# Attention weighing in quarters of the TensorE array and the output projection in row halves, with the partial sums added on other engines

**Trace summary.** One profiled execution on the slowest core, in us unless ns is written; L12 is line 12 of the kernel. 1 busy time (PEld: TensorE's weight loads), 2 busy tenths in 40 slices (PEclk: granted clock), 3 DMA queues, 4 the chain that ended last, 5 costly groups with the idle time before them and its releaser, 6 DMA issues.

```text
span 3802.6 us, 85989 instructions
## 1 busy us (share of the span) xinstructions
PE 3754.3 (99%) x33280; PEld 2601.8 (68%) x33280; DVE 2548.9 (67%) x5124; ACT 2178.2 (57%) x3607; POOL 1315.4 (35%) x1158
## 2 busy tenths in 40 slices
PE   7999999999999999999999999999999999999998
PEld 6888888888875666666666666666666666666665
DVE  5344433433428777777777777777777777777775
ACT  3232232232317777776777677767777677767774
POOL 0000000000004544545445445454454545444544
PEclk9999999999999999999999999999999999999999
DMA  6544544445445555555555555555555555555553
GB/s 238 188 188 160 204 181 171 190 174 188 188 166 154 153 154 153 159 152 153 158 151 159 153 149 162 149 157 153 153 159 150 154 157 151 160 152 150 160 150 97
DMA packets 295022, 617.84 MB, mean 162 GB/s; under 512 B 29200, under 2 KB 61968, under 8 KB 294672
## 3 DMA queue, kind: packets, MB, share of 16 engines
q1 hardware_dynamic: 294672, 613.01, 52.3%
HBM read 411.57 MB, written 201.33 MB: 161 GB/s over the span
## 4 chain that ended last, share of the span: by engine, by line
PE 69%; DVE 0%; DMA 0%; issue 0%; ACT 0%; DVEq 0%; SPq 0%
PE o_ps L765 25%; PE s_ps L736 19%; PE t_ps L750 15%; PE y_ps L777 10%; DMA k_hl<-qk_scratch 0%; DVE probs L672 0%; DVE pT L683 0%; DVE xy L696 0%; DVE oT_lo L690 0%; DVE low L672 0%; ACT oT_hi L645 0%; DVE recip L678 0%; DVEq L60 0%; SPq L60 0%
## 5 line engine op out<-in xcount | busy, mean ns | idle before, releaser
L604 POOL TENSOR_SCALAR probs<-probs,recip 128x1024 f32<-128x1024 f32 x1024 | 1153.7, 1127 | 2458.8 <-DVE recip L678 2458.8
L672 DVE CUSTOM_DVE_ANT_0 probs<-s_ps,mask 128x1024 f32<-128x1024 f32 x1024 | 1246.6, 1217 | 59.2 <-PE s_ps L736 59.1
L630 ACT ACTIVATE probs<-probs,low 128x1024 f32<-128x1024 f32 x1024 | 1182.3, 1155 | 98.4 <-DVE low L672 98.4
L636 ACT COPY pT<-t_ps 128x512 f32<-128x512 f32 x1024 | 601.7, 588 | 659.9 <-PE t_ps L750 649.5
L765 PE MATMUL o_ps<-pT,v_sb 128*64 128x512 f32 x4096 | 963.1, 602 | 0.9 <-DVE pT L683 0.9
L683 DVE COPY pT<-t_ps 128x512 f32<-128x512 f32 x1024 | 698.2, 682 | 393.2 <-PE t_ps L750 378.2
L750 PEld LDWEIGHTS t_ps<-ident,probs 64*128 64x128 f32 x16384 | 636.9, 138 | 429.3 <-issue 364.5
L750 PE MATMUL t_ps<-ident,probs 64*128 64x64 f32 x16384 | 704.7, 225 | 10.7 <-DVE pT L683 10.6
L736 PE MATMUL s_ps<-k_hl,q_hh 64*128 64x512 f32 x4096 | 687.4, 411 | 5.5 <-PEq L94 4.2
L765 PEld LDWEIGHTS o_ps<-pT,v_sb 128*64 128x64 f32 x4096 | 260.4, 136 | 393.3 <-issue 367.6
L363 DVE SCALAR_TENSOR_TENSOR lo_out<-qk_ps,bqk,hi_out 128x1024 fp32r<-128x1024 f32 x128 | 164.4, 1284 | 434.6 <-ACT hi_out L274 434.6
(11 more groups left out here) (60 smaller groups left out, 3874.7 us busy)
## 6 DMA issues: line engine op xcount, KB each, us to landing
k_hl<-qk_scratch SPq DMA_DIRECT2D x512, 256.0 KB, 4.2
qk_scratch<-hi_out SPq DMA_DIRECT2D x128, 512.0 KB, 2.6
qk_scratch<-lo_out SPq DMA_DIRECT2D x128, 512.0 KB, 2.6
q_hh<-qk_scratch SPq DMA_DIRECT2D x256, 256.0 KB, 4.0
q_ll<-qk_scratch SPq DMA_DIRECT2D x256, 256.0 KB, 4.2
v_sb<-v_scratch SPq DMA_DIRECT2D x128, 512.0 KB, 4.9
v_scratch<-v_out SPq DMA_DIRECT2D x64, 512.0 KB, 2.9
xy<-in_x SPq DMA_DIRECT2D x128, 256.0 KB, 2.7
```

Of the source, the lines that this page charges most:

```text
L604: nc.gpsimd.tensor_scalar(probs[:, j, :], probs[:, j, :], recip[:, j:j + 1], 1.0, ALU.mult, ALU.mult).then_inc(normed, 1)
L630: nc.scalar.activation(probs[:, j, :], probs[:, j, :], ACT.Exp, bias=low[:, j:j + 1], scale=-1.0, accum_out=total[:, j:j + 1]).then_inc(ex ...
L636: nc.scalar.copy(pT[:, slot, hd, :, (2 * qt + 1) * HD:(2 * qt + 2) * HD], t_ps[1][:, :].rearrange("p (t n) -> p t n", t=T)).then_inc(kept[ ...
L672: nc.vector.tensor_tensor_reduce(probs[:, j, :], s_ps[k % 2][:, :], mask[:, qt, :], 1.0, 3.0e38, ALU.add, ALU.min, low[:, j:j + 1]).then_i ...
```

**Timings so far.**

| what | us |
|---|---|
| median of 3 runs (3803.81 to 3804.43) | 3804.04 |
| the profiled execution, its own time | 3804.41 |
| its span in the trace | 3802.6 |
| TensorE busy | 3754.3 (99%) |
| VectorE busy | 2548.9 (67%) |
| ScalarE busy | 2178.2 (57%) |
| GpSimd busy | 1315.4 (35%) |
| share of the chain that ended last: TensorE | 69% |
| of it `weigh`, `score`, `turn`, `project_out` | 25%, 19%, 15%, 10% |
| one exponential of 128x1024 on ScalarE (x1024) | 1.155 |
| one copy of 128x512 from PSUM on ScalarE (x1024) | 0.588 |
| one copy of 128x512 from PSUM on VectorE (x1024) | 0.682 |
| one score block taken out on VectorE, 128x1024 (x1024) | 1.217 |
| one normalisation of 128x1024 on GpSimd (x1024) | 1.127 |

**Task.**

```python
h = jnp.maximum(_layernorm(x, axis=-1), 0.0)
q = (h @ Wq + bq).reshape(b, n, H, HD)
k = (h @ Wk + bk).reshape(b, n, H, HD)
v = (h @ Wv + bv).reshape(b, n, H, HD)
scores = jnp.einsum('bqhd,bkhd->bhqk', q, k) / jnp.sqrt(jnp.float32(HD))
scores = scores + (1.0 - adj)[None, None, :, :] * -1000000000.0
attn = jax.nn.softmax(scores, axis=-1)
out = jnp.einsum('bhqk,bkhd->bqhd', attn, v).reshape(b, n, d)
x = x + out @ Wo + bo
```

**Modification.**

`weigh` now uses quarters of the array, 64 keys by 64 columns, so that the two halves of the keys go to two PSUM banks. `project_out` uses row halves of 64 rows by 128 columns, again one bank for each half. Both share one pair of banks, `y_ps[0]` and `y_ps[1]`. ScalarE copies the second bank to SBUF (`part_o`, `part_y`), VectorE adds the first one to it (`sum_o`) or to the residual (`add_half`), and GpSimd forms the low part (`o_low`) and adds the copied half of the projection (`add_y`). TensorE waits for those readers before each use of the pair. At the end of the last batch the late projections use the score banks, and two transfer steps move by one. The cut diff:

```diff
@@ -477,7 +477,7 @@
-    V_AT, Y_AT, X_AT = 3, 4, 5
+    V_AT, Y_AT, X_AT = 3, 5, 6
...
+        y_part = sb("y_part", [P, D], F32)
+        o_part = sb("o_part", [P, BANK], F32)
+        o_sum = sb("o_sum", [P, BANK], F32)
...
-        o_ps = ctx.enter_context(nc.psum_tensor("o_ps", [P, BANK], F32))
-        y_ps = ctx.enter_context(nc.psum_tensor("y_ps", [P, BANK], F32))
+        y_ps = [ctx.enter_context(nc.psum_tensor(f"y_ps{h}", [P, BANK], F32)) for h in range(2)]
...
+
+        def score_halves(t):
+
+            return [s_ps[t % 2][:, cols] for _, cols in halves()]
...
+            def o_low(b, u):
+                wait_apart(pool, o_hi_made, b * US + (u + 1), pool_passed)
+                pair, half = u % PAIRS, u % US // PAIRS
+                cols = slice(half * BANK, (half + 1) * BANK)
+                nc.gpsimd.tensor_tensor(oT_lo[:, pair, cols], o_sum[:, :], oT_hi[:, pair, cols].bitcast(F32),
+                                        ALU.subtract).then_inc(o_lo_made, 1)
+
+            def add_y(b, t):
+                pool.wait_ge(y_parted, b * T + (t + 1))
+                wait_apart(pool, y_half_added, b * T + (t + 1), pool_passed)
+                nc.gpsimd.tensor_tensor(xy[:, t % 2], xy[:, t % 2], y_part[:, :], ALU.add).then_inc(y_added, 1)
+
             def batch(b, first, last):
                 for k in range(BT):
+                    for back, t in outs(k, first, 2):
+                        add_y(b - back, t)
+                    if k % UT == TAKE_AT and (not first or k >= TAKE_BACK * UT):
+                        o_low(b, k // UT - TAKE_BACK)
                     if not first or k >= 1:
                         norm(b, k - 1)
                     for back, t in outs(k, first):
...
+            def part_o(b, u):
+
+                act.wait_ge(weighed, b * US + (u + 1))
+                after(act, o_summed, b * US + u)
+                nc.scalar.copy(o_part[:, :], y_ps[1][:, :]).then_inc(o_parted, 1)
+
             def o_high(b, u):
-                act.wait_ge(weighed, b * US + (u + 1))
+                act.wait_ge(o_summed, b * US + (u + 1))
                 b, u = (b, u) if u >= 0 else (b - 1, u + US)
                 if b > 0 and u % PAIRS == 0:
                     act.wait_ge(y_ready, (b - 1) * T + 4 * (u // PAIRS + 1))
                 pair, half = u % PAIRS, u // PAIRS
-                nc.scalar.copy(oT_hi[:, pair, half * BANK:(half + 1) * BANK], o_ps[:, :]).then_inc(o_hi_made, 1)
+                nc.scalar.copy(oT_hi[:, pair, half * BANK:(half + 1) * BANK], o_sum[:, :]).then_inc(o_hi_made, 1)
+
+            def part_y(b, t, y):
+
+                act.wait_ge(y_ready, b * T + (t + 1))
+                after(act, y_added, b * T + t)
+                nc.scalar.copy(y_part[:, :], y).then_inc(y_parted, 1)
 
             def batch(b, first, last):
                 for k in range(1, BT, 2):
+                    for back, t in outs(k, first, 1):
+                        part_y(b - back, t, y_ps[1][:, :])
                     if k % UT == TAKE_AT and (not first or k >= TAKE_BACK * UT):
-                        o_high(b, k // UT - TAKE_BACK)
+                        part_o(b, k // UT - TAKE_BACK)
                     for j in (k, k + 1):
                         if not first or j >= LAG:
                             keep_half(b, j - LAG)
+                        if j == k and k % UT == TAKE_AT and (not first or k >= TAKE_BACK * UT):
+                            o_high(b, k // UT - TAKE_BACK)
                         exp(b, j - 1)
...
-            def add_y(b, t):
+            def sum_o(b, u):
+
+                dve.wait_ge(o_parted, b * US + (u + 1))
+                after(dve, o_lo_made, b * US + u)
+                nc.vector.tensor_tensor(o_sum[:, :], y_ps[0][:, :], o_part[:, :], ALU.add).then_inc(o_summed, 1)
+
+            def add_half(b, t, y):
                 dve.wait_ge(y_ready, b * T + (t + 1))
                 dve.wait_ge(xbo_made, b * T + (t + 1))
-                nc.vector.tensor_tensor(xy[:, t % 2], y_ps[:, :], xy[:, t % 2], ALU.add).then_inc(y_added, 1)
+                nc.vector.tensor_tensor(xy[:, t % 2], y, xy[:, t % 2], ALU.add).then_inc(y_half_added, 1)
 
             def batch(b, first, last):
                 for k in range(BT):
                     if not first or k >= LAG:
                         keep_half(b, k - LAG)
                     if k % UT == TAKE_AT and (not first or k >= TAKE_BACK * UT):
-                        o_low(b, k // UT - TAKE_BACK)
+                        sum_o(b, k // UT - TAKE_BACK)
                     for back, t in outs(k, first, 1):
-                        add_y(b - back, t)
+                        add_half(b - back, t, y_ps[0][:, :])
                     take_low(b, k)
                     if not first or k >= 1:
                         invert(b, k - 1)
...
-                    if not (isinstance(b, int) and b * US + u == 0):
-                        pe.wait_ge(o_lo_made, b * US + u)
+                    after(pe, o_summed, b * US + u)
+                    for taken in (y_half_added, y_parted):
+                        after(pe, taken, min(b * T + u - 4, (B - 1) * T + 2))
                 for t in tiles:
-                    for hd in range(2):
-                        rows = slice(hd * HD, (hd + 1) * HD)
-                        mm = pe.matmul(o_ps[rows, :], v_sb[:, slot, t, rows], pT[:, slot, hd, t, :],
-                                       start=(t == 0), stop=(t == T - 1))
+                    for h in range(2):
+                        for hd in range(2):
+                            keys, dims = slice(h * HD, (h + 1) * HD), slice(hd * HD, (hd + 1) * HD)
+                            mm = pe.matmul(y_ps[h][dims, :], v_sb[keys, slot, t, dims], pT[keys, slot, hd, t, :],
+                                           start=(t == 0), stop=(t == T - 1))
                 if tiles[-1] == T - 1:
                     mm.then_inc(weighed, 1)
 
-            def project_out(b, t):
+            def project_out(b, t, y, c):
+
                 toks = slice(t * P, (t + 1) * P)
-                pe.wait_ge(o_lo_made, b * US + PAIRS * (t // 4 + 1))
-                if b * T + t > 0:
-                    pe.wait_ge(y_added, b * T + t)
+                pe.wait_ge(o_lo_made, b * US + PAIRS * (t // 4) + c + 1)
+                for n, (l, r) in enumerate(((oT_hi, Wo_hi), (oT_hi, Wo_lo), (oT_lo, Wo_hi))):
+                    for h in range(2):
+                        rows = slice(h * HD, (h + 1) * HD)
+                        mm = pe.matmul(y[h], l[rows, c, toks], r[rows, c, :],
+                                       start=(c == 0 and n == 0), stop=(c == PAIRS - 1 and n == 2))
+                if c == PAIRS - 1:
+                    mm.then_inc(y_ready, 1)
+
+            def project_late(b, t):
+                if t < 4:
+                    pe.wait_ge(masked, B * BT)
+                else:
+                    for taken in (y_half_added, y_parted):
+                        pe.wait_ge(taken, b * T + t - 1)
                 for c in range(PAIRS):
-                    for n, (l, r) in enumerate(((oT_hi, Wo_hi), (oT_hi, Wo_lo), (oT_lo, Wo_hi))):
-                        mm = pe.matmul(y_ps[:, :], l[:, c, toks], r[:, c, :],
-                                       start=(c == 0 and n == 0), stop=(c == PAIRS - 1 and n == 2))
-                mm.then_inc(y_ready, 1)
+                    project_out(b, t, score_halves(t), c)
 
             def batch(b, first, last):
                 if first:
@@ -789,7 +854,11 @@
                         if not (last and k == BT - 1):
                             score(b, k + 1, first)
                     for back, t in outs(k, first):
-                        project_out(b - back, t)
+                        for taken in (y_half_added, y_parted):
+                            after(pe, taken, (b - back) * T + t)
+                        after(pe, o_summed, b * US + k // UT - 1)
+                        for c in range(PAIRS):
+                            project_out(b - back, t, (y_ps[0][:, :], y_ps[1][:, :]), c)
                     for back, step in ((2, k % UT + UT), (1, k % UT)):
                         if step in WEIGH_AT and (not first or k >= back * UT):
                             weigh(b, k // UT - back, WEIGH_AT[step])
...
```

More of the change, by code:

```diff
@@ L523, in attend_stage @@
         weighed = sem("weighed")
+        o_parted = sem("o_parted")
+        o_summed = sem("o_summed")
         o_hi_made = sem("o_hi_made")
@@ L526, in attend_stage @@
         y_ready = sem("y_ready")
+        y_parted = sem("y_parted")
+        y_half_added = sem("y_half_added")
         y_added = sem("y_added")
@@ L621, in flush @@
                     add_bo(b - 1, t)
+                    if t == 2:
+                        o_low(b, -2)
+                    if t == 4:
+                        o_low(b, -1)
+                    add_y(b - 1, t)
             every_batch(pool, batch, flush)
@@ L653, in batch @@
                             keep_half(b, j - LAG)
```

(21 more changed lines are left out.)

**Predicted.** The prediction took TensorE to bound the kernel, busy in nearly all of each 20.6 us unit. A wait of 1.2 us over some 122 units adds 146 us to 3804, less a few for cheaper switches: 3940 us, range 3850 to 4000.

**After the run.** New time over old: 1.0468, so slower.

The changed kernel took 3982.96 us (median of 4 runs, 3981.42 to 3984.84) beside 3804.23 us for the kernel before: a ratio of 1.0468, 95% interval 1.0455 to 1.0481. The forecast was 3940 us, 3850 to 4000.

What follows compares the result with a forecast made beforehand.

Steps and rivals of the forecast that it cites:

- the shared banks would turn a harmless lateness into a wait: Weighing at 2414.29 must wait until the projection before it is taken out; VectorE's add, ending 2414.62, is already 0.3 us late.
- VectorE's sum of the two halves of the keys would push back ScalarE's exponentials: ScalarE makes two copies before two exponentials, where it made one; exponentials, normalisation and bias add come some 0.9 us later.
- The size of the wait's net cost: Weighing after a projection starts about 0.3 + 0.9 = 1.2 us late; over some 122 units +146 us.
- the about 10 taken off for cheaper changes of array shape: Later weighings: partly cheaper array-shape switches were to take a few us off the +146 us.
- the gain of the projection would be swallowed: Row halves should free the projection of the switch loss, but this gain lies ahead of the weighing's wait and is swallowed.
- quarters would keep the cost of a change of array shape: Weighing: quarters still have another width, so most of the switch loss, about 0.15 us at exit and perhaps 0.2 at entry, stays.

**Why the prediction was right, and where its terms were off.**

The main cause of the slower time is one wait: in 122 units TensorE began the weighing that follows a projection 1.62 us late, since that weighing uses the banks from which the projection is taken out, and VectorE could not take it out before GpSimd had added the bias to the residual. With nothing changed but the place of this bias add in GpSimd's order, the kernel took 3785.4 us instead of 3983.0, below the 3804 of the kernel before. The difference, 197.5 us, is 122 x 1.62.

- **That the shared banks would turn a harmless lateness into a wait** was right. In the kernel before, VectorE's add ended 0.33 us after the next weighing had started, and nothing minded, as the projection had a bank of its own and its next use was most of a unit away. Sharing the bank put that add on TensorE's path: with the weighing put back into column halves, but the bank still shared, the weighing was still 0.86 us late and the kernel took 3877.3 us.
- **That VectorE's sum of the two halves of the keys would push back ScalarE's exponentials, and with them the bias add,** was right, with 0.9 us put down for it. With the high part made after the exponentials (and the low part after the bias add), the weighing came 0.86 us late instead of 1.62, and the kernel took 3883.6 us, so the share was 0.76 us. Not only the second copy did it: ScalarE also stood idle for 0.70 us until VectorE's sum was there.
- **The size of the wait's net cost was too small:** 1.2 us a unit were forecast, 1.36 came. Left out was the time from the end of VectorE's add to the start of the weighing, 0.25 us in the changed kernel and also with the weighing put back in column halves. The lateness of the add that the kernel before already had (0.33), this 0.25 and the 0.76 make 1.34 us. That the forecast came as near as it did is in part luck, since 0.9 instead of 0.76 made up for over half of the missing 0.25. Of the 43 us between 3940 and 3983, the unit's cost is 20 (166 instead of 146), the about 10 taken off for cheaper changes of array shape did not come, and the two ends are 10.6.
- **That the gain of the projection would be swallowed** was right. The row halves save 0.28 us a projection, but the weighing's start was set by the other chain, so TensorE only waited that much longer. With column halves in the weighing and the bias add moved ahead, the gain shows: a unit takes 20.33 instead of 20.61 us, and the kernel 3769.7 us.
- **That quarters would keep the cost of a change of array shape** was right, but the 10 us that the forecast took off for partly cheaper changes in the weighing did not come. A block of three tiles took 2.74 us in quarters and 2.73 in column halves, and a weighing still starts 0.59 us after the transposes begin, where a projection in row halves now starts after 0.46 us. The Trainium skill, in "TensorEngine Tiling (Array Packing)", section Key Properties, states that a change of the tiling mode drains TensorE while a change of tile does not. The trace agrees as far as a delay shows it: behind transposes that follow scores, a block of 64 rows by 128 columns, their own shape, starts after 0.46 us, and both 128 by 64 and 64 by 64 start after 0.59 us.
- **Not in the forecast at all** were the two ends, and both come from the order of the work on ScalarE and GpSimd. In the first batch TensorE waited four times for the transposes' banks, 2.1 us instead of 1.33, and the first projection came 3.6 us later; with the quarters kept and only the high and low part made later, the waits were 1.33 us again and nothing was lost there, so it was ScalarE's order and not the quarters. At the end TensorE waited 4.10 us for the last transposes instead of 1.43, since VectorE's add waited 4.66 us for the bias, which GpSimd added only behind the low part and the copied half, and VectorE's copy stood behind that add. TensorE's granted clock then stood at half, 1.2 GHz, so that the last weighing took 8.79 instead of 7.09 us; the end is 7 us longer.

**What to carry to other kernels.**

When two uses are given one PSUM bank, list everything that must happen before the bank comes free, with what each of those steps waits for on other engines, and compare the end of that chain in the trace with the next use. That the engines which empty the bank have idle time is no proof, as VectorE idled 1.82 us before the add that held TensorE. An operand that is ready early, such as a residual plus bias, should be made ahead of the work that is late: one moved instruction was worth 197.5 us here, and it cost GpSimd nothing, as it went where GpSimd had waited. Here an array shape paid only where it joined neighbours of the same shape: row halves beside row halves saved 0.28 us a projection, and quarters beside row halves saved nothing. The Trainium skill, in "TensorEngine Tiling (Array Packing)", section PSUM Bottleneck, warns that tiling speeds up TensorE and not the way out of PSUM; here the way out cost the time and the tiling of the weighing gave none.

**What the runs showed of the hardware that was not expected.**

The four quarters ran beside each other on float32 data without loss: 24 passes of 512 columns in 2.74 us, where 12 of twice the rows took 2.73 us. And matching the number of rows was not enough to make a change of shape cheaper: from the start of a block of transposes (64 by 128, behind scores) to the start of the block behind it, it was 0.59 us both to quarters of 64 by 64 and to column halves of 128 by 64, and 0.46 us to row halves of 64 by 128. Whether the column width alone makes this difference is not shown, since the weighing works on float32 and the projection on float32r data, and no run separates the two.
